# Attention stage of a two-layer graph network: messages on GpSimd, the one-hot on VectorE in one comparison, and decoding a chunk ahead

### What is the reference?

```python
h = jnp.maximum(_layernorm(x, axis=-1), 0.0)           # x: (3125, 512) f32
# graph attention over 50000 edges, 8 heads; rows = src, cols = dst
q = (h @ Wq + bq).reshape(N, DH, NH)
k = (h @ Wk + bk).reshape(N, DH, NH); v = k
scores = jnp.einsum('edh,edh->eh', q[rows], k[cols])
m = jax.ops.segment_max(scores, rows, num_segments=N)
ex = jnp.exp(scores - m[rows])
denom = jax.ops.segment_sum(ex, rows, num_segments=N)
msgs = (ex / denom[rows])[:, None, :] * v[cols]
out = jax.ops.segment_sum(msgs, rows, num_segments=N)
x = x + out.reshape(N, HIDDEN) @ Wo + bo
# second layer: mean of relu(layernorm(x)) over the in-edges, two linear maps, residual
```

### Which lines change?

GpSimd no longer makes `oh`; it makes the messages of tiles 0 to 5 of each chunk, in two batches of three tiles, and issues the next chunk's gathers behind them. ScalarE makes those of tiles 6 to 16. VectorE makes no messages in the full chunks; it makes the whole `oh` of a chunk by one comparison with a copy of the iota in PSUM. It decodes a chunk two ahead, near the end of the chunk's work, and the merge and the comparison stand behind the third group's product and the second group's reduction. TensorE adds its first messages behind the third group in place of the second.

```diff
--- before.py
+++ after.py
@@ -186,6 +186,7 @@
         degp = turn[1][0:WIN, KC * WIN:KC * WIN + 1]
         copied = [wide[k][:, D:2 * D] for k in range(2)]
         late_iota = sums[:, 512:512 + WIN]
+        early_iota = turn[0][:, 384:384 + WIN]
         totp = tiny[:, 0:2 * NW].rearrange("p (j w) -> p j w", j=2)
         turned_keys = [sums[:, 0:COLS], sums[:, COLS:2 * COLS]]
 
@@ -255,9 +256,11 @@
         fade_ready, faded_ready, others_ready, alpha_turned, alpha_ready = (sem(n) for n in ("fade_ready", "faded_ready", "others_ready", "alpha_turned", "alpha_ready"))
 
         Q_GROUPS = [(t, min(2, CT - t)) for t in range(0, CT, 2)]
-        MT = 3
+        MT = 6
+        MADE = [(0, 3), (3, 3)]
         TT = 12
-        SEG = [0, 2, 1, 1, 1, 1, 1, 1, 3]
+        SEG = [0, 0, 2, 2, 1, 1, 1, 1, 3]
+        MERGE_AT = 2
         MID_SEG = 2
         EARLY = sum(SEG)
         assert len(SEG) == len(Q_GROUPS) and MT <= EARLY
@@ -431,7 +434,7 @@
                 store_table(1)
                 sp.wait_ge(tabs_done, 2 * 16)
                 sp.wait_ge(stored_keys[1], 16)
-                hold(sp, "sp", at["pk_free"], g + 3)
+                hold(sp, "sp", at["pk_free"], g + 4)
                 for n in range(2):
                     load_chunk(1, ag, n, n)
                 sp.wait_ge(tail_ready, TT // 4)
@@ -532,18 +535,22 @@
 
             gather(at, ktab, rows, 0, 0)
 
-            def one_hot(g, b):
-
-                gp.wait_ge(at["decode"], g * 4 + 4)
-                hold(gp, "pool", at["acc_ready"], g + 1)
-                for t in range(CT):
-                    last = gp.tensor_scalar(oh[:, b, t, :], iota[:, 0:WIN], loc[:, b, t + 1:t + 2], None, ALU.is_equal)
-                last.then_inc(at["oh_ready"], 1)
+            def messages(g, b):
+
+                hold(gp, "pool", exp_ready, g + 1)
+                hold(gp, "pool", msgs_free, g + 1)
+                for t0, k in MADE:
+                    for u in range(2):
+                        weights = den_in[1 - b][:, t0:t0 + k, u, :].unsqueeze(3).to_broadcast([128, k, HH, DH])
+                        out, k_rows = (v.rearrange("p t (h d) -> p t h d", h=HH) for v in (msgs[:, t0:t0 + k, u, :], rows[:, 1 - b, t0:t0 + k, u * HD:(u + 1) * HD]))
+                        last = gp.tensor_tensor(out, k_rows, weights, ALU.mult)
+                    last.then_inc(msg_ready, 1)
+                hold(gp, "pool", msg_ready, (g + 1) * len(MADE))
+                gp.sem_inc(at["rows_free"][0], 1)
 
             def attend(g, b, i):
-                given(gp, within(g + 1, count), lambda: gather(at, ktab, rows, g + 1, 1 - b, 0, PARTS[2][0]))
-                one_hot(g, b)
-                given(gp, within(g + 1, count), lambda: gather(at, ktab, rows, g + 1, 1 - b, PARTS[2][0], CT))
+                messages(g, b)
+                given(gp, within(g + 1, count), lambda: gather(at, ktab, rows, g + 1, 1 - b))
             chunks(gp, count, attend)
 
 
@@ -706,9 +713,9 @@
                 act.wait_ge(act_msg_ready, g * (CT - MT) + 12 - MT)
                 act.sem_inc(at["rows_free"][2], 1)
                 messages(g, b, 13, CT, act_msg_ready)
-                window_out(g, b)
                 act.wait_ge(act_msg_ready, (g + 1) * (CT - MT))
                 act.sem_inc(at["rows_free"][3], 1)
+                window_out(g, b)
                 scale_sums(g, b)
 
             def last(g, b, i):
@@ -868,8 +875,8 @@
                         pe.wait_ge(tail_ready, t // 4 + 1)
                 elif t >= MT:
                     pe.wait_ge(act_msg_ready, g * (CT - MT) + t - MT + 1)
-                elif t == 0:
-                    pe.wait_ge(msg_ready, g + 1)
+                elif t in [t0 for t0, _ in MADE]:
+                    pe.wait_ge(msg_ready, g * len(MADE) + [t0 for t0, _ in MADE].index(t) + 1)
                 if t == 0:
                     pe.wait_ge(at["acc_free"], g + 1)
                     pe.wait_ge(at["oh_ready"], g + 1)
@@ -1253,22 +1260,43 @@
                 dve.wait_ge(s["pk_in"][b], i * loads * 16 + loads * 16)
                 dve.tensor_scalar(idx[:, b, :], pk[:, b, 1:CT + 1], 2 ** SHIFT - 1, None, ALU.bitwise_and).then_inc(s["idx_ready"], 1)
 
-            def decode(s, g, b, i, loads=2, ops=3, whole_decode=True):
+            def decode(s, g, b, i, whole_decode=True):
                 if whole_decode:
-                    row_ids(s, b, i, loads)
-                lo, hi = (0, CT + 2) if ops > 3 else (1, CT + 1)
-                dve.tensor_scalar(keyi[:, lo:hi], pk[:, b, lo:hi], SHIFT, None, ALU.logical_shift_right).then_inc(s["decode"], 1)
+                    row_ids(s, b, i)
+                dve.tensor_scalar(keyi[:, 1:CT + 1], pk[:, b, 1:CT + 1], SHIFT, None, ALU.logical_shift_right).then_inc(s["decode"], 1)
                 dve.tensor_copy(first_chunk[:, b, :], par[:, b, 1:2]).then_inc(s["decode"], 1)
-                if ops > 3:
-                    dve.tensor_scalar(node_id[:, b:b + 1], lane[0:WIN, :], par[0:WIN, b, 0:1], -float(MID), ALU.add, ALU.add).then_inc(s["decode"], 1)
-                dve.wait_ge(s["decode"], g * ops + ops - 1)
-                dve.tensor_scalar(loc[:, b, lo:hi], keyi[:, lo:hi], par[:, b, 0:1], None, ALU.subtract).then_inc(s["decode"], 1)
-                if ops > 3:
-                    dve.tensor_scalar(ohT[:, b, :], near[:, b, :], node_id[:, b:b + 1], None, ALU.is_equal).then_inc(ohT_ready, 1)
-                    dve.wait_ge(ohT_ready, g + 1)
-                dve.wait_ge(s["decode"], g * ops + ops)
+                dve.wait_ge(s["decode"], g * 3 + 2)
+                dve.tensor_scalar(loc[:, b, 1:CT + 1], keyi[:, 1:CT + 1], par[:, b, 0:1], None, ALU.subtract).then_inc(s["decode"], 1)
+                dve.wait_ge(s["decode"], g * 3 + 3)
                 dve.wait_ge(s["idx_ready"], g + 1)
                 dve.sem_inc(s["pk_free"], 1)
+
+            def decode_ids(g, b, i):
+
+                row_ids(at, b, i, 5)
+                dve.tensor_scalar(keyi[:, :], pk[:, b, :], SHIFT, None, ALU.logical_shift_right).then_inc(at["decode"], 1)
+                dve.tensor_scalar(node_id[:, b:b + 1], lane[0:WIN, :], par[0:WIN, b, 0:1], -float(MID), ALU.add, ALU.add).then_inc(at["decode"], 1)
+                if not isinstance(g, int) or g >= 2:
+                    dve.wait_ge(others_ready, g)
+                dve.tensor_copy(first_chunk[:, b, :], par[:, b, 1:2]).then_inc(at["decode"], 1)
+                dve.wait_ge(at["decode"], g * 4 + 3)
+                dve.tensor_scalar(loc[:, b, :], keyi[:, :], par[:, b, 0:1], None, ALU.subtract).then_inc(at["decode"], 1)
+
+            def decode_window(g, b):
+
+                dve.wait_ge(at["decode"], g * 4 + 3)
+                dve.tensor_scalar(ohT[:, b, :], near[:, b, :], node_id[:, b:b + 1], None, ALU.is_equal).then_inc(ohT_ready, 1)
+                dve.wait_ge(ohT_ready, g + 1)
+                dve.wait_ge(at["decode"], g * 4 + 4)
+                dve.wait_ge(at["idx_ready"], g + 1)
+                dve.sem_inc(at["pk_free"], 1)
+
+            def early_hot(g, b):
+
+                dve.wait_ge(at["acc_ready"], g + 1)
+                dve.wait_ge(at["decode"], g * 4 + 4)
+                dve.tensor_tensor(oh[:, b, :, :], early_iota.unsqueeze(1).to_broadcast([128, CT, WIN]),
+                                  loc[:, b, 1:CT + 1].unsqueeze(2).to_broadcast([128, CT, WIN]), ALU.is_equal).then_inc(at["oh_ready"], 1)
 
             def late_hot(g, b):
                 dve.tensor_tensor(late_oh[:, b, :, :], late_iota.unsqueeze(1).to_broadcast([128, CT, WIN]),
@@ -1312,7 +1340,10 @@
             dve.sem_inc(acc_scaled, 1)
             dve.sem_inc(at["oh_ready"], 1)
             count = chunk_count(dve, 0)
-            decode(at, 0, 0, 0, 5, 4)
+            then(dve.tensor_copy(early_iota, iota[:, 0:WIN]))
+            for b in range(2):
+                decode_ids(b, b, 0)
+                decode_window(b, b)
             flags(0, 0)
             chunk_tables(1)
 
@@ -1353,11 +1384,6 @@
 
             def attend(g, b, i):
                 st = Steps(at["step"], g, 2 * len(Q_GROUPS) + 10)
-                decode(at, g + 1, 1 - b, i + b, 5, 4)
-                merge_former(g, b, i)
-                dve.wait_ge(msgs_free, g + 1)
-                messages(g, b, [(0, MT)], msg_ready)
-
                 made, summed = [], []
                 for n in range(len(Q_GROUPS) + 1):
                     if n < len(Q_GROUPS):
@@ -1370,15 +1396,15 @@
                             st.seen(summed[n - 3])
                         made.append(st.mark(dve.tensor_tensor(prod[:, n % 3, 0:k * D], wide[n % 2][:, 0:k * D],
                                                               rows[:, b, t0:t0 + k, :].rearrange("p t d -> p (t d)"), ALU.mult)))
-                    if n == 1:
-                        dve.wait_ge(msg_ready, g + 1)
-                        dve.sem_inc(at["rows_free"][0], 1)
                     if n > 0:
                         t0, k = Q_GROUPS[n - 1]
                         st.seen(made[n - 1])
```

(6 more changed lines are left out.)

### What does the profiler show before the change?

How to read it: one execution, slowest core, us unless ns; L and a number is a source line. 1 busy time by engine, 2 the same in 40 slices (tenths; PEclk the granted TensorE clock), 3 DMA queues, 4 the chain that set the end, 5 groups by cost and what they waited for, 6 DMA issues and landing times.

```text
span 2125.9 us, 24672 instructions
## 1 busy us (share of the span) xinstructions
PE 1674.0 (79%) x5735; PEld 983.4 (46%) x5735; DVE 1422.6 (67%) x2732; ACT 1163.9 (55%) x3986; POOL 1085.8 (51%) x1321
## 2 busy tenths in 40 slices
PE   5999818888788887878888878953957977977978
PEld 2444305555565565556555563421423433433433
DVE  7999877878777787877777754642534644644643
ACT  4555353889887889888797862421212312312312
POOL 0000046767676676767676700154645565565661
PEclk9999958999999999999998998976978988989989
DMA  7222255454545555454554529364656666666662
GB/s 183 73 73 73 67 168 167 124 166 132 168 145 162 159 144 165 134 166 141 162 159 126 161 56 227 83 183 138 192 143 176 183 198 177 181 195 188 180 197 74
DMA packets 133205, 318.10 MB, mean 150 GB/s; under 512 B 41908, under 2 KB 42158, under 8 KB 133044
## 3 DMA queue, kind: packets, MB, share of 16 engines
q0 software_dynamic: 70240, 229.93, 37.2%
q1 hardware_dynamic: 62804, 86.44, 14.9%
HBM read 280.43 MB, written 35.86 MB: 149 GB/s over the span
## 4 chain that ended last, share of the span: by engine, by line
PE 35%; DVE 23%; issue 20%; another core or an unknown queue 14%; DMA 4%; ACT 2%; DVEq 1%; POOL 1%; SPq 0%; POOLq 0%; ACTq 0%
PE wide L814 12%; PE wide L905 8%; PE sums L877 8%; DVE nodes L1380 3%; DVE late_rows L1483 2%; DMA h2tab<-node 2%; PE sums L979 2%; DVE nodes L1326 1%; DVE late_oh L1274 1%; DVE nodes L1371 1%; PE wide L827 1%; DVE node L1267 1%; PE wide L960 1%; PE wide L832 1%
## 5 line engine op out<-in xcount | busy, mean ns | idle before, releaser
L665 ACT ACTIVATE nodes<-arena,nodes 128x64 f32<-128x64 f32 x2840 | 682.8, 332 | 1.2 <-PE sums L877 1.2
L516 POOL DMA_INDIRECT arena<-ktab,idx x425 | 414.6, 976 | 280.7 <-DVEq L1375 147.6
L877 PE MATMUL sums<-nodes,oh 128*125 128x260 f32 x1768 | 488.5, 421 | 86.1 <-DVE nodes L1326 86.1
L516 POOL DMA_INDIRECT late_rows<-h2tab,idx x425 | 404.4, 952 | 284.3 <-issue 138.3
L814 PE MATMUL wide<-w_sb,node 128*125 128x512 f32 x1000 | 477.9, 623 | 31.4 <-ACT node L745 19.3
L877 PEld LDWEIGHTS sums<-nodes,oh 128*125 128x125 f32 x1768 | 355.1, 206 | 169.3 <-DVE nodes L1326 97.9
L905 PE MATMUL wide<-q_win,node 125*128 125x512 bf16 x1275 | 326.9, 396 | 28.7 <-DVEq L1379 19.1
L1371 DVE TENSOR_TENSOR nodes<-wide,arena 128x1024 f32<-128x1024 f32 (+1 forms) x225 | 258.9, 1160 | 83.1 <-PE wide L905 51.0
L814 PEld LDWEIGHTS wide<-w_sb,node 128*125 128x125 f32 x1000 | 191.4, 198 | 249.8 <-issue 214.1
L745 ACT ACTIVATE node<-wide 128x500 f32<-128x500 f32 x51 | 28.8, 586 | 428.1 <-PE wide L960 250.0
L1380 DVE TENSOR_REDUCE nodes<-nodes 128x16 f32<-128x1024 f32 (+1 forms) x225 | 256.8, 1151 | 0.0
(11 more groups left out here) (210 smaller groups left out, 1592.2 us busy)
## 6 DMA issues: line engine op xcount, KB each, us to landing
node<-node_tab SPq DMA_DIRECT2D x27, 531.2 KB
q_win<-qtab SPq DMA_DIRECT2D x26, 336.0 KB
arena<-ktab,idx POOLq DMA_INDIRECT x425
late_rows<-h2tab,idx POOLq DMA_INDIRECT x425
h2tab<-node POOLq DMA_DIRECT2D x25, 250.0 KB, 2.7
node<-h2tab SPq DMA_DIRECT2D x26, 224.0 KB
qtab<-q_win SPq DMA_DIRECT2D x17, 336.0 KB
nodes<-x SPq DMA_DIRECT2D x5, 1120.0 KB
```

What stands on the lines that cost most here:

```text
L516: gp.indirect_dma_start(into[:, b, t, :], None, tab, bass.IndirectOffsetOnAxis(ap=idx[:, b, t:t + 1], axis=0)).then_inc(s["rows_in"][b][PA ...
L665: last = act.activation(msgs[:, t, h // HH, h % HH * DH:(h % HH + 1) * DH], rows[:, 1 - b, t, h * DH:(h + 1) * DH], ACT.Copy, scale=den_in ...
L877: last = pe.matmul(halves[:, u, :], oh[:, 1 - b, t, :], rhs[side][:, t, u, :], start=t == 0, stop=t == CT - 1)
```

### What were the times without the change?

| | |
|---|---|
| time, median of 3 (lowest to highest) | 2122.82 us (2095.26 to 2134.32) |
| profiled execution: its own time, its span | 2127.71 us, 2125.9 us |
| PE busy | 1674.0 us (79%) |
| DVE busy | 1422.6 us (67%) |
| ACT busy | 1163.9 us (55%) |
| POOL busy | 1085.8 us (51%) |
| messages on ACT, L665 | x2840, 682.8 us |
| gathers of key rows on POOL, L516 | x425, 414.6 us |
| PE additions of messages, L877 | x1768, 488.5 us, 86.1 us idle before them |

### Faster or slower?

The edit cost 12.1% of the run time.

| | before | after |
|---|---|---|
| time, median | 2126.47 us (2095.26 to 2155.67, 10 runs) | 2372.93 us (2358.91 to 2382.75, 10 runs) |
| ratio after to before | | 1.1206, 95% interval 1.1151 to 1.1261 |
| span of the profiled execution | 2125.9 us | 2380.6 us |
| ScalarE's first to last exponential (the attention) | 965.5 us | 1228.4 us |
| one chunk, mean of the same 18 chunks | 37.39 us | 47.81 us |

The kernel is 12% slower. All of it is in the attention: 263 us there, against 255 us of the span. 17 us of this lie in the first chunk (90.3 us between the first two exponentials, 73.1 before). The full chunks behind it take about 10.4 us more each. The last one, in which GpSimd has no next chunk to fetch for, takes 38.8 us, 0.7 more than before.

What follows compares the result with a forecast made beforehand. No engine fills a 37.0 us chunk; VectorE's chain from scans to scans sets the period. Head gain of 4 to 6 us less added work nets 1.4 us, times 25, 35 us: 2087 us, range 2040 to 2130.

Steps and rivals of the forecast that it cites:

- a gain of 1.4 us a chunk: Attention, 25 chunks: 4 to 6 us back at the head, less costs behind the third group; 35 us in all.
- its account of GpSimd: Attention chunk: four message pieces 7.6 us, 17 gathers with gaps 21.7 us; GpSimd needs 29 us, under the period.
- the only danger it saw: Attention chunk: a piece takes GpSimd 4 us, 38.5 us a chunk sets the period, 2160 us; slower by over 2%: 0.08.
- sums that end later than drawn: Head of the chunk: if VectorE's wait until 838.43 means later sums, the first product comes up to 2 us later than 836.
- The head of the chunk: Chunk start: first product waits for TensorE alone, not merge and messages; near 836 instead of 841.77, giving back 4 to 6 us.
- within the slack: Decoding, 1.5 us, moves to the end of the chunk, into the slack before the first product near 836.
- The cost behind the third group: Behind the third group: merge 1.6 us, comparison 2.37 us, and 0.3 us of stall from TensorE's later first tiles.

### Why was the prediction wrong?

The prediction was 2087 us, faster by 2%, on a gain of 1.4 us a chunk. Measured were 2372.93 us against 2126.47, ratio 1.1206 (1.1151 to 1.1261), a loss of 10.4 us a chunk.

**The main cause: GpSimd's gathers now come in an unbroken run of twelve.** Before, the one-hots stood between the seventh and the eighth gather of a chunk. In the changed kernel GpSimd first makes its messages and then issues twelve gathers without a pause, 15 us long, before it waits for ScalarE. Late in such a run TensorE's results come 5 to 6 us late and ScalarE's activations come 0.70 us and more apart in place of 0.24, until about 2.4 us behind the last gather. The step from the fourth to the fifth product grew from 3.42 to 8.82 us, and TensorE, idle so long, did the next groups at half clock, another 3.1 us. With a pause behind the seventh gather, nothing else changed, the kernel took 2204.78 us, 168 less (143 of them in the attention), and the step was 3.07 us. In the changed kernel's own last chunk, which has no gathers, it was 3.05 us. In the old kernel the gathers in one run, nothing else changed, cost 76 us (2183.25 against 2107.3 us beside it) and brought the same kind of wait, 8.85 us in the chunk looked at. Fetching a quarter of each row (2362.49 us) or half of the rows (2378.67 us) left the wait as it was. So it is the run of instructions, not the bytes and not the rows.

How an engine that only issues gathers holds two others is not shown. The trace has one lead. In 20 chunks of the changed kernel, between 18.3 and 25.7 us after the exponential, none of the 67 packets that bring instructions (queues 8 and 14 of the profile) is recorded; ScalarE is slowed from about 20 to 24.7. ScalarE's held activations wait for no semaphore either. A supply of instructions that stands still would fit both, but engines held by something else would also ask for none, and no run varied it.

**The step of the prediction that failed** is its account of GpSimd. It summed GpSimd's work to 29 us, found that under the period, and took it as harmless; the only danger it saw was that a message piece would take 4 us (38.5 us a chunk by its account; its own terms, 16 and 21.7, add up to 37.7). A piece took 1.475 us, less than the 1.9 assumed, and GpSimd was idle 17 us ahead of its messages. What counted was the order of its instructions, which the sum doesn't hold. The profile of before had shown the effect: VectorE waited 3.39 us for TensorE's sums, released by "remote", while TensorE's matmuls were drawn as over 3.9 us earlier (834.5 against 838.43 us), behind a run of ten gathers whose last one is this:

```profile
835.83 0.95 POOL L516 DMA_INDIRECT arena<-ktab,idx  x1 [0.30 <-issue]
```

Over 18 chunks this wait was 1.8 us in the mean, and it ended 1.5 to 2.0 us behind the last gather. With the gathers of the old kernel in one run, which puts the run elsewhere, it was 0.16 us. The prediction saw the gap, and took it for sums that end later than drawn. It did not ask what else ran at that time.

**The head of the chunk came out as forecast, in part for another reason.** The forecast was that the first product would start 4 to 6 us sooner once it no longer waited for the merge and the messages. It started 4.8 us sooner after the exponential (2.64 us in place of 7.41). About 1.4 us of this is the hold that left this place, not the work that did: with its gathers in one run the old kernel, merge and messages where they were, started the product at 6.05 us. The decoding, put at 1.5 us "within the slack", shows as 1.0 us more between the last product and the next exponential, so that it was not free; net 3.8 us were gained.

**The cost behind the third group was mis-sized.** The merge and the comparison were put at 4.3 us with their stall. From the first to the fourth product the chunk lost 5.7 us (13.24 against 7.56). The comparison took 2.37 us and the merge 1.9, together the 4.3 put down; what was missed is TensorE, which had nothing to do for 4.22 us until the merge was through and then ran at 1.2 GHz: 3.80 us for eight matmuls that take 2.02 us at 2.4 GHz. The Trainium skill, "TensorE: Matmul & The Clock Gate", section "What's actually happening", says that a clock gate sets the rate by how busy TensorE has recently been, with the two levels; the trace agrees, with 0.57 granted behind this idle stretch and 0.51 behind the next. With the merge moved back behind the first product the changed kernel took 2275.09 us, 3.1 us a chunk less.

**The account of a chunk**, in us, after less before: exponential to first product -4.8, to the fourth +5.7, to the fifth +5.4, to the seventh +3.1 (the half clock), to the ninth 0.0, to the next exponential +1.0; together +10.4. With both corrections, the pause and the early merge, the kernel took 2166.05 us, 1.0208 of the kernel before (1.0124 to 1.0293): the two account for most of the loss, and what is left of the change gains nothing. There a run of ten gathers still stands in the chunk. What the change would be worth without any hold was not measured; the last chunk alone, with the early merge and no gathers, took 34.8 us.

**Not the traffic.** With a quarter of each row fetched, at a DMA share of 0.18 in place of 0.41, the wait was the same. The Trainium skill, "SBUF — State Buffer", section "Who interferes with whom", which is about the engines' ports to that memory, has DMA never contending with a compute engine, and TensorE and ScalarE never waiting for anyone. On the traffic the runs agree. On the second, both engines were held here while GpSimd issued gathers, 5 to 6 us a chunk; whether at a port or elsewhere is not shown. That sentence of the Trainium skill is no promise that they are never held.

### What carries over to other kernels?

An engine with time to spare is not free to be rearranged: when work is moved off or onto GpSimd, look at how many gathers it then issues in a row, and keep other work or a wait between them. Here seven in a row cost little, ten about 2 us (1.8 in the old kernel, 2.7 with the pause) and twelve 5 to 6 us; how long the pause must be was not tested. Where a row says "remote" and the engine named as the source was long done, look at what every other engine does until the wait ends, before a change moves that work. And work that TensorE must wait for is dearer in the middle of its stream than its own duration: add the half clock behind the wait.

### What did the runs show of the hardware that was not expected?

- A run of twelve indirect gathers on GpSimd, one each 1.25 us, delays TensorE's results by 5 to 6 us and spaces ScalarE's activations, otherwise 0.24 us apart, 0.70 us apart (up to 1.4) in its last part. The hold ends about 2.4 us behind the last gather, 2.9 with half of the rows; in both 17.1 to 17.2 us behind the first. VectorE's own instructions kept their durations (1.22 us a product).
- The hold doesn't depend on the bytes (512 or 2048 a row) or on the rows (64 or 128 a gather), and the start of the hold varies: in the kernel with the early merge the fifth product was held in some chunks and came through in others (it started 14.9 us after the exponential in some, 25.1 in another).
- A matmul's drawn end can be far from its result. The matmuls for the held product are drawn until 819.54 us, and their semaphore was raised at 825.82. The granted clock does not settle when TensorE stopped: it fell at 822.57 us, behind the drawn end as well.
- GpSimd multiplies 128x768 f32 in 1.475 us, VectorE in 0.955 us, a ratio of 1.54. The Trainium skill, "GPSIMD Engine Reference", section "Engine selection", puts two-input work on GpSimd at about twice VectorE's time; the trace has less.
